# Moving the loads of weights and constants into earlier stages of a two-layer transformer kernel

## The diff under test

Buffers for weights and constants become buffers of the program, and their loads move: those of window attention (half, bias) to the end of the setup's loads; those of the gelu experts, of the attention output and of the first projection into window attention; those of the second projection into the attention output; those of the linear experts into dense attention. The stage that loads waits for them at the end of SyncE's program, and the waits at the head of the stages that use them go. The block and heads tables are loaded once for both projections. In window attention GpSimd copies the first input before it clears and fills the other buffers, and TensorE waits for those only at its first use (n == M0). In dense attention the first stacks are issued ahead of the eight loads of constants, and TensorE waits for the constants at g == 2, where they are first used. Search attention is untouched.

```diff
...
@@ -98,6 +98,9 @@
                     sp.dma_start(x_rows[:, TB * b:TB * b + TB, :], x_src[:, TB * b:TB * b + TB, :]).then_inc(x_loaded, 16)
+                sp.dma_start(m.half[:, :], a["c_half"]).then_inc(ahead, 16)
+                sp.dma_start(m.bias[:, :, :, :, :], a["c_bias"]).then_inc(ahead, 16)
+                sp.wait_ge(ahead, 32)
...
@@ -346,35 +348,43 @@
             def _(sp_):
-                sp_.dma_start(half[:, :], a["c_half"]).then_inc(s_const, 16)
-                sp_.dma_start(bias[:, :, :, :, :], a["c_bias"]).then_inc(s_const, 16)
+                ahead = [(m.ge_w1[:, :, :], a["L0_ffn_w1"].rearrange("e p f -> p e f"))]
+                ahead += [(m.ge_w2[:, :, k_, :], a["L0_ffn_w2"][:, k_ * P:(k_ + 1) * P, :].rearrange("e p f -> p e f")) for k_ in range(2)]
+                ahead += [(m.block[:, :], a["c_block"]), (m.heads[:, :], a["c_heads"]), (m.ao_w[:, :], a["L1_attn_Wo"]),
+                          (m.ao_b[:, :], a["L1_attn_bo"].rearrange("(p o) -> p o", o=1))]
+                ws, bs = [a[f"L1_attn_W{x}"] for x in "qkv"], [a[f"L1_attn_b{x}"] for x in "qkv"]
+                w_, cols_, bv_ = m.proj["ps"]
+                ahead += [(w_[:, i, :], ws[i]) for i in range(3)]
+                ahead += [(cols_[:, i:i + 1], bs[i].rearrange("(p o) -> p o", o=1)) for i in range(2)]
+                ahead += [(bv_[:, :], bs[2].rearrange("(o d) -> o d", o=1).to_broadcast([P, P]))]
+                for dst, src in ahead:
+                    sp_.dma_start(dst, src).then_inc(s_const, 16)
+                sp_.wait_ge(s_const, 16 * len(ahead))
...
             def _(pool):
-                pool.memset(hs[:, :, WINDOW + S:], 0.0).then_inc(s_zero, 1)
-                pool.memset(kT[:, :, :, 0:WINDOW], 0.0).then_inc(s_zero, 1)
-                pool.memset(pr[:, :, :, :, :], 0.0).then_inc(s_zero, 1)
-                pool.memset(pick[:, :, :], 0.0).then_inc(s_zero, 1)
-                pool.wait_ge(s_const, 32)
-                pool.wait_ge(s_zero, 4)
-                for g in range(PAIRS):
-                    pool.tensor_copy(pick[:, g, g:HEADS:PAIRS], half[:, P:P + 2]).then_inc(s_zero, 1)
-
                 def slot(b, t, j):
...
                         pool.tensor_copy(hs[:, 1 - j, 0:WINDOW + S], m.hT[:, b + 1, :]).then_inc(s_hs, 1)
+                    if t == 0 and fixed(b) and b == -1:
+                        pool.memset(hs[:, :, WINDOW + S:], 0.0).then_inc(s_zero, 1)
+                        pool.memset(pick[:, :, :], 0.0).then_inc(s_zero, 1)
+                        pool.wait_ge(s_zero, 2)
+                        for g in range(PAIRS):
+                            pool.tensor_copy(pick[:, g, g:HEADS:PAIRS], half[:, P:P + 2]).then_inc(s_zero, 1)
+                        pool.memset(kT[:, :, :, 0:WINDOW], 0.0).then_inc(s_zero, 1)
+                        pool.memset(pr[:, :, :, :, :], 0.0).then_inc(s_zero, 1)
...
             def _(pe):
-                pe.wait_ge(s_const, 32)
-                pe.wait_ge(s_zero, 4 + PAIRS)
-
                 def project(b, j, n):
...
+                    if fixed(b) and b == 0 and n == M0:
+                        pe.wait_ge(s_zero, 4 + PAIRS)
                     wait(pe, s_free, USES * b + n - 1)
...
@@ -516,8 +526,6 @@
             def _(dve):
-                dve.wait_ge(s_const, 32)
-
                 def logits(b, t, j):
...
@@ -601,12 +609,10 @@
         hs = sb("hs", [P, 2, S])
-        w_q, w_k, w_v = (sb(n, [P, P]) for n in ("w_q", "w_k", "w_v"))
-        cols = sb("cols", [P, 2])
+        w_, cols, bv = m.proj["ps" if sparse else "pd"]
+        w_q, w_k, w_v = (w_[:, i, :] for i in range(3))
+        block, heads = m.block, m.heads
         bq = sb("bq", [P, 1])
-        bv = sb("bv", [P, P])
-        block = sb("block", [P, P])
-        heads = sb("heads", [P, HEADS])
         qkc = sb("qkc", [P, 2, 3, S])
...
@@ -628,17 +634,6 @@
         WR = KINDS * 3 * 16
-        if sparse:
-            srcs = [a[f"L1_attn_W{x}"] for x in "qkv"], [a[f"L1_attn_b{x}"] for x in "qkv"]
-        else:
-            wqkv, bqkv = a["L1_ffn_W_qkv"], a["L1_ffn_b_qkv"]
-            srcs = [wqkv[:, k * P:(k + 1) * P] for k in range(3)], [bqkv[k * P:(k + 1) * P] for k in range(3)]
-        loads = [(w_q[:, :], srcs[0][0]), (w_k[:, :], srcs[0][1]), (w_v[:, :], srcs[0][2]),
-                 (cols[:, 0:1], srcs[1][0].rearrange("(p o) -> p o", o=1)),
-                 (cols[:, 1:2], srcs[1][1].rearrange("(p o) -> p o", o=1)),
-                 (bv[:, :], srcs[1][2].rearrange("(o d) -> o d", o=1).to_broadcast([P, P])),
-                 (block[:, :], a["c_block"]), (heads[:, :], a["c_heads"])]
-
         def batches(eng, emit):
...
@@ -656,9 +651,6 @@
             def _(sp):
-                for dst, src in loads:
-                    sp.dma_start(dst, src).then_inc(s_load, 16)
-
                 def spread(b, j, kind, split, k):
...
@@ -720,7 +712,6 @@
             def _(pe):
-                pe.wait_ge(s_load, 16 * len(loads))
...
@@ -781,7 +772,6 @@
             def _(act):
-                act.wait_ge(s_load, 16 * len(loads))
                 act.activation(bq[:, :], cols[:, 0:1], ACT.Copy, scale=float(HD1) ** -0.5).then_inc(s_bq, 1)
...
@@ -825,7 +815,6 @@
             def _(dve):
-                dve.wait_ge(s_load, 16 * len(loads))
...
@@ -1746,11 +1735,6 @@
             def _(sp):
-                for slot in range(4):
-                    for par in range(2):
-                        sp.dma_start(stack_k[64 * par + ROWS:64 * par + ROWS + STAT, slot, :, :],
-                                     a["c_stat1"][:, 0, :, :]).then_inc(s_load, 16)
-
                 def stacks(b, r):
...
@@ -1760,6 +1744,14 @@
                 stacks(0, 0)
+                for slot in range(4):
+                    for par in range(2):
+                        sp.dma_start(stack_k[64 * par + ROWS:64 * par + ROWS + STAT, slot, :, :],
+                                     a["c_stat1"][:, 0, :, :]).then_inc(s_load, 16)
+                sp.dma_start(m.li_w[:, :, :], a["L1_ffn_W_experts"].rearrange("e p f -> p e f")).then_inc(s_next, 16)
+                sp.dma_start(m.li_gw[:, :], a["L1_ffn_W_gate"]).then_inc(s_next, 16)
+                sp.dma_start(m.li_b[:, :], a["L1_ffn_b_experts"]).then_inc(s_next, 16)
+                sp.dma_start(m.li_gb[:, :], a["L1_ffn_b_gate"].rearrange("(o d) -> o d", o=1).to_broadcast([P, EX])).then_inc(s_next, 16)
...
@@ -1779,10 +1771,10 @@
                 steps(sp, emit, B - 1)
+                sp.wait_ge(s_next, 64)
...
             def _(pe):
-                pe.wait_ge(s_load, 16 * 8)
                 pe.wait_ge(s_init, 1)
...
@@ -1809,6 +1801,8 @@
                             if s == 0:
+                                if isinstance(g, int) and g == 2:
+                                    pe.wait_ge(s_load, 16 * 8)
                                 wait(pe, s_st[r % 2], 64 * (alike(r, batch, 2) + 1))
...
@@ -1871,7 +1865,6 @@
                 dve.memset(u_p[:, :], 0.0).then_inc(s_init, 1)
-                dve.wait_ge(s_load, 16 * 8)
...
@@ -1916,7 +1909,7 @@
         sem = lambda n: nc.alloc_semaphore("ao_" + n)
-        w_o, bo = sb("w_o", [P, P]), sb("bo", [P, 1])
+        w_o, bo = m.ao_w, m.ao_b
         aT, y = sb("aT", [P, 2, S]), sb("y", [P, 2, S])
...
@@ -1924,13 +1917,18 @@
             def _(sp):
-                sp.dma_start(w_o[:, :], a["L1_attn_Wo"]).then_inc(s_load, 16)
-                sp.dma_start(bo[:, :], a["L1_attn_bo"].rearrange("(p o) -> p o", o=1)).then_inc(s_load, 16)
+                ws = [a["L1_ffn_W_qkv"][:, i * P:(i + 1) * P] for i in range(3)]
+                bs = [a["L1_ffn_b_qkv"][i * P:(i + 1) * P] for i in range(3)]
+                w_, cols_, bv_ = m.proj["pd"]
+                for i in range(3):
+                    sp.dma_start(w_[:, i, :], ws[i]).then_inc(s_load, 16)
+                for i in range(2):
+                    sp.dma_start(cols_[:, i:i + 1], bs[i].rearrange("(p o) -> p o", o=1)).then_inc(s_load, 16)
+                sp.dma_start(bv_[:, :], bs[2].rearrange("(o d) -> o d", o=1).to_broadcast([P, P])).then_inc(s_load, 16)
+                sp.wait_ge(s_load, 16 * 6)
...
             def _(pe):
-                pe.wait_ge(s_load, 32)
-
                 def turn(b):
...
@@ -1957,7 +1955,6 @@
             def _(dve):
-                dve.wait_ge(s_load, 32)
                 for b in range(B):
...
@@ -1989,24 +1986,15 @@
         if gelu:
-            w1 = sb("w1", [P, EX, FF])
-            w2 = sb("w2", [P, EX, 2, P])
+            w1, w2 = m.ge_w1, m.ge_w2
             act_ = sb("act", [P, 2, 2, S])
...
             up_p = pb("up_p", [P, 2, 2, S])
-            loads = [(w1[:, :, :], a["L0_ffn_w1"].rearrange("e p f -> p e f")),
-                     ] + [(w2[:, :, k, :], a["L0_ffn_w2"][:, k * P:(k + 1) * P, :].rearrange("e p f -> p e f")) for k in range(2)]
             NOUT = EX
         else:
-            wexp = sb("wexp", [P, EX, P])
-            gw = sb("gw", [P, EX])
-            gb = sb("gb", [P, EX])
```

(39 more changed lines are left out.)

## The computation

```python
mod = (_silu(L0_c) @ L0_wmod).reshape(L0_c.shape[0], 6, 1, -1)
sa, ca, ga, sb, cb, gb = (mod[:, 0], mod[:, 1], mod[:, 2], mod[:, 3], mod[:, 4], mod[:, 5])
...
h = _layernorm(x, axis=-1) * (1 + ca) + sa
x = x + ga * _L0_attn_ref(h, ...)      # softmax over a window of 16 keys back
h = _layernorm(x, axis=-1) * (1 + cb) + sb
x = x + gb * _L0_ffn_ref(h, L0_ffn_router_w, L0_ffn_w1, L0_ffn_w2)
...                                    # the six parts of mod again, from L1_c and L1_wmod
h = _layernorm(x, axis=-1) * (1 + ca) + sa
x = x + ga * _L1_attn_ref(h, ...)      # top_k of each row of scores, zeros elsewhere, softmax
h = _layernorm(x, axis=-1) * (1 + cb) + sb
x = x + gb * _L1_ffn_ref(h, ...)       # dense attention + sum of two gated linear experts
return x
```

## The kernel as it stood

| what | value |
| --- | --- |
| median of 3 runs | 3437.98 us (3434.65 to 3440.35) |
| the profiled execution: time, span | 3432.16 us, 3430.4 us |
| busy: TensorE (PE) matmul, VectorE (DVE), ScalarE (ACT), GpSimd (POOL) | 78%, 67%, 63%, 34% |
| all DMA queues issued by the kernel | 10.4% of 16 engines' span |

### Its profile

How to read it: one execution, slowest core, us unless ns; L and a number is a source line. 1 busy time by engine, 2 the same in 40 slices (tenths; PEclk the granted TensorE clock), 3 DMA queues, 4 the chain that set the end, 5 groups by cost and what they waited for, 6 DMA issues and landing times. The chain is left out here.

```text
span 3430.4 us, 65810 instructions
## 1 busy us (share of the span) xinstructions
PE 2677.5 (78%) x16015; PEld 1051.4 (31%) x16015; DVE 2309.0 (67%) x4828; ACT 2148.7 (63%) x4878; POOL 1172.9 (34%) x2719
## 2 busy tenths in 40 slices
PE   5989887997635867877777888787777765888877
PEld 4555555775401111111111111121111241222234
DVE  3666553333746878778787787787886446888745
ACT  2555533332488867888878888887884244777710
POOL 0000000000057756666666766766766000000000
PEclk8999998998955555556656555655766677999978
DMA  2000000000910000100100000100000033111000
GB/s 61 2 2 2 2 2 25 1 0 7 295 25 24 26 22 19 30 21 25 30 21 25 28 22 25 29 21 26 21 25 20 2 125 92 40 39 39 25 7 25
DMA packets 130917, 109.40 MB, mean 32 GB/s; under 512 B 14952, under 2 KB 129928, under 8 KB 130512
## 3 DMA queue, kind: packets, MB, share of 16 engines
q1 hardware_dynamic: 130512, 105.37, 10.4%
HBM read 61.67 MB, written 42.47 MB: 30 GB/s over the span
## 5 line engine op out<-in xcount | busy, mean ns | idle before, releaser
L1425 ACT ACTIVATE se_junk<-se_score,se_nt 128x512 bf16<-128x512 f32 x1024 | 725.1, 711 | 83.6 <-POOL se_nt L1186 53.9
L1170 POOL TENSOR_TENSOR se_work<-se_side,se_score 128x512 f32<-128x512 bf16 x512 | 586.4, 1164 | 169.9 <-DVE se_ext L1483 160.1
L1561 DVE TENSOR_SCALAR se_drop<-se_g_p 128x512 bf16<-128x512 f32 x512 | 352.0, 687 | 205.5 <-PE se_g_p L1366 192.4
L1445 ACT ACTIVATE se_w<-se_h_p 128x512 f32<-128x512 f32 x512 | 301.1, 588 | 290.2 <-PE se_h_p L1376 289.7
L1476 DVE TENSOR_SCALAR_CACHE_REDUCE se_score<-se_cb 128x512 f32<-128x512 f32 x512 | 347.0, 680 | 132.0 <-PE se_cb L1344 118.9
L1366 PE MATMUL se_g_p<-se_stack_q,se_stack_k 54*128 54x512 bf16 x512 | 282.3, 551 | 185.4 <-DVE se_drop L1561 179.1
L1429 ACT ACTIVATE se_side<-se_score,se_level 128x512 bf16<-128x512 f32 x512 | 362.3, 713 | 3.6 <-POOL se_level L1192 3.0
L1882 DVE TENSOR_REDUCE dn_stat<-dn_s_p 128x2 f32<-128x1024 f32 x256 | 306.1, 1220 | 61.9 <-PE dn_s_p L1820 58.5
L1483 DVE MAX8 se_ext<-se_work 128x8 f32<-128x512 f32 x512 | 344.4, 684 | 0.0
L1862 ACT ACTIVATE dn_e<-dn_h_p 128x512 f32<-128x512 f32 x512 | 276.9, 595 | 81.0 <-PE dn_h_p L1807 79.1
L1375 PE MATMUL se_h_p<-se_drop,se_neg_i 128*128 128x512 bf16 x512 | 283.6, 554 | 56.0 <-ACT se_w L1445 54.0
(11 more groups left out here) (347 smaller groups left out, 4742.6 us busy)
## 6 DMA issues: line engine op xcount, KB each, us to landing
se_stack_k<-parts SPq DMA_DIRECT2D x128, 96.0 KB, 2.6
parts<-ps_part SPq DMA_DIRECT2D x24, 384.0 KB, 3.3
parts<-ps_part SPq DMA_DIRECT2D x24, 256.0 KB, 2.6
se_score_q<-parts SPq DMA_DIRECT2D x64, 96.0 KB, 2.3
se_score_k<-parts SPq DMA_DIRECT2D x64, 96.0 KB, 2.4
se_stack_q<-parts SPq DMA_DIRECT2D x64, 96.0 KB, 2.3
parts<-pd_part SPq DMA_DIRECT2D x16, 384.0 KB, 3.2
dn_stack_q<-parts SPq DMA_DIRECT2D x64, 96.0 KB, 2.3
```

The lines of the kernel that those rows point to most:

```text
L1170: pool.tensor_tensor(work[:, j % 8, :], side[:, j, :], score[:, (r - back) % 2, j, :], ALU.mult).then_inc(s_wk, 1)
L1425: act.activation(junk[:, n % 2, :], score[:, p, col, :], ACT.Sign, bias=nt[:, p, col:col + 1], accum_out=cs[:, p, rnd, col:col + 1]).then_ ...
L1445: act.activation(w[:, ch % 2, i, :], h_p[:, :], ACT.Exp).then_inc(s_exp, 1)
L1561: dve.tensor_scalar(drop[:, ch % 2, i, :], g_p[:, :], 0.0, None, ALU.is_lt).then_inc(s_mk, 1)
```

## Expected

Stages run one after another, so TensorE's waits at their starts count in full. Shorter waits and issue time sum to 31.0 us, plus 3 for the linear experts' remainder and the clock: 34 us less, 3404 us, range 3394 to 3418.

## Timing with the edit

The edit saved 1.5% of the run time.

The changed kernel takes 3386.38 us (median of 4 runs, 3381.57 to 3390.59), the kernel before beside it 3439.16 us (4 runs): a ratio of 0.9853 with a 95% interval of 0.9834 to 0.9872. That is 52.8 us less; 34 were forecast. The profiled execution took 3381.57 us with a span of 3379.8 us, 50.6 us less than the span before.

The account below looks back on a forecast made before the run.

Parts of the forecast that it names:

- The direction and the main cause: At stage starts: TensorE's first matmul waits for loads or clearing; what is taken off comes off the total; faster 0.95.
- The sum of the borders: Savings at seven stage starts, from 8.4 us at the gelu experts to 2.0 at the attention output: 31.0 us together.
- 4.1 us of TensorE's wait: Gelu experts' start: 4.1 of 12.48 us remain without the loads, saving 8.4; same remainder assumed at five other starts.
- 2.8 us of issue time at dense attention: Dense attention's start: eight constant loads no longer stand ahead of the first stacks, saving 2.8 us of issue time.
- a smaller remainder: Linear experts' start: less than 4.1 us of wait should remain; covered, together with the clock, by 3 us added.
- the 3 us for TensorE's clock: Some stage starts: shorter pauses may leave the clock less lowered; 3 us added for this and the linear experts' remainder.
- the slower end: Whole kernel: strongest way is search attention's clock falling from 0.59 to 0.57, giving about 3451 us; slower 0.02.
- a lower clock in search attention: Search attention: shorter pauses ahead could lower its clock from 0.59 to 0.57, adding 47 us of TensorE busy time.
- the moved loads: Earlier stages have small DMA share; setup's extra two fit; dense attention's second stacks delayed about 4 us, but covered.

## Looking back

### Why the prediction was wrong

**The direction and the main cause were right.** The forecast said that the stages run one after another, that TensorE's first matmul of a stage waits for that stage's own loads or clearing, and that what is taken from those waits comes off the total. It is so: with the waits gone the time from the last work ahead of a border to the first matmul behind it fell from 49.0 to 14.0 us over seven borders, in the mean of two traces each. Those 35.0 us are the main cause of the gain, 35.0 of 50.5 us between the mean spans. With the loads of five stages issued and waited for again at their starts, the kernel took 3424.9 us in place of 3386.4, and in the trace of that kernel these five borders were 25.3 us longer again.

**The sum of the borders was 4 us short.** The forecast read at the gelu experts that 4.1 us of TensorE's wait would remain without the loads, took the same remainder off the waits of five other stages, added 2.8 us of issue time at dense attention, and came to 31.0 us. The waits that remained were 3.6 to 3.8 us at five starts and 2.1 at the linear experts. In the order window attention, gelu experts, first projection, attention output, second projection, dense attention, linear experts, 5.4, 8.4, 6.1, 2.0, 4.2, 2.8 and 2.1 us were forecast, and 5.8, 8.7, 6.1, 2.5, 5.0, 2.9 and 4.0 were measured. The largest miss is the linear experts, where the forecast itself expected a smaller remainder but did not work it out.

**The step that failed is the 3 us for TensorE's clock.** The forecast said that the linear experts' remainder would be smaller and that shorter pauses may leave the clock less lowered at some starts, and added 3 us for the two together, 34 in all. The borders alone took these 3 us and one more (35.0), so nothing was left for the clock. The stretches between the borders, which the sum put at nothing beyond that, gave 15.5 us. Without these the kernel would have taken about 3402 us, inside the range of 3394 to 3418. The gain from the clock was not at the starts but in the stages behind them.

The largest part, 7.4 us, is the layer norm ahead of the second projection. In three traces with TensorE's wait for loads at the attention output's start (two of the kernel before, one with only the gelu experts' loads moved) it took 39.0 us, in the three without that wait 31.7. The granted clock fell from 1.00 to 0.50 inside its runs of one-column matmuls in the one case and held in the other. The wait at the attention output's start causes most of this, not the shorter pauses elsewhere: with nothing but that stage's two loads moved in the kernel before (2.5 us less wait) the norm fell to 31.7 us, and with those two loads alone put back into the changed kernel it rose to 35.3 us and the kernel to 3393.9 us. That it rose to 35.3 and not to 39.0 shows that something else in the change has a part too; what, is open. Whether the moment of the start or the length of the pause decides is not shown.

Another 3.9 us between the mean spans came from dense attention. Its last 20 us ran at a granted clock of 0.55 in both traces before, and at 1.00 and 0.75 in the two after. With the loads of five stages put back it ran at 0.50 there and took 424.0 us, longer than before (420.5), although its own issues stood in the new order; so the time follows the clock there, and the new order by itself does not shorten it.

**The rest stays open.** The 4.2 us that are left of the 15.5 are the net of all other stretches: 2.6 us less in the norm behind the gelu experts and 1.9 less in search attention, 1.1 more in the first norm and 1.1 more in the first projection, and smaller pieces. Each of these four differs by 4 to 9 us between two traces of one and the same program (that norm took 36.2 and 32.2 us in two traces of the kernel before), so the 4.2 us cannot be given to the change. Dense attention took 420.5 to 420.7 us in four traces with its old order of issues and 414.7 to 424.0 in four with the new one. That the clock at its end differs is shown; what sets it there was not tried.

The Trainium skill says in "TensorE: Matmul & The Clock Gate" (Part 1: The HAM clock gate) that the window by which the clock is judged is free-running and does not start anew with the kernel. The first norm of the changed kernel, which differs between two executions of one program, agrees with that (31.1 and 35.0 us); the last norm, which repeats to 0.1 us, does not show it. In the same section the Trainium skill puts the penalty of the clock's ramp under 1% of a typical kernel's span and advises not to fit a specific count of slow matmuls. No run here singles out that penalty. One norm's 7.4 us are only 0.2% of the time, but more than a fifth of what was forecast for the whole change.

**What did not come true of the slower end.** The forecast named a lower clock in search attention as the strongest way to it. From that stage's first matmul to the attention output's first, with the 2.5 us of that border in it, it took 1772.2 and 1776.0 us before and 1766.3 and 1773.1 us after: no loss. Nor do the moved loads show a price: setup's end did not move (the first norm began at 34.82 and 33.34 us before, 34.20 and 34.56 after), and dense attention's first group of heads was done 45.1 us after the first matmul before and 44.7 after, although its second stacks stand behind twelve other loads.

### What to carry to other kernels

Where a program is a row of stages that meet at a border, read for each border the time from the last work ahead to the first matmul behind, and price each on its own; with loads moved into earlier stages, 1.4 to 2.1 us remained here of 4 to 10 at six borders, and 4.0 of 6.9 at dense attention, which still waits for data of the stage before. Then give the range room for TensorE's clock in the stages behind: here a wait shorter by 2.5 us made an untouched stage 7.3 us shorter. To tell that from the direct gain, take a second trace of each kernel and compare stage by stage, not the totals.

### What the runs showed of the hardware that was not expected

TensorE's granted clock fell to 0.50 while the engine was busy without a pause by the trace, in a run of one-column matmuls (0.97 up to 2749.6 us, 0.50 from there to 2756.0). Whether it did depended on a wait at the start of the stage in front: 2.5 us less of it made the norm 7.3 us shorter. In this place the norm's time repeated from trace to trace to 0.1 us (39.06, 39.02 and 38.97; 31.67, 31.65 and 31.72). In others it did not, with the same program: the first norm took 34.97 and 31.09 us in two executions of the changed kernel.
